# Gated linear attention: decay sums with channels on partitions instead of tokens

## The chip, the cores and the metric

The kernel runs on one core of a Trainium2 chip. The metric is the device time of one execution in microseconds (us). Before the change it is 2476.96 us, the median of three runs (2476.94 to 2478.38). The profile was taken from one more execution of 2478.13 us.

## The reference

The input is 8 sequences of 1024 rows with 512 channels. Each row passes a cross-attention stage (left alone by the change) and then a mixture of gated linear attention. Cut to what the change touches:

```python
def chunk_gla(q, k, v, gk, C=64):            # gk: per-channel log decay, <= 0
    g = jnp.cumsum(gc, axis=1)                # running sum inside a chunk of 64 rows
    g_last = g[:, -1]
    qg = qc * jnp.exp(g)
    kg = kc * jnp.exp(-g)
    A = einsum('cthd,cshd->chts', qg, kg) * tril
    o_intra = einsum('chts,cshe->cthe', A, vc)
    k_out = kc * jnp.exp(g_last[:, None] - g)
    chunk_kv = einsum('cthd,cthe->chde', k_out, vc)
    # S_next = S * exp(g_last) + chunk_kv ; o_inter = qg @ S
...
o = gla(q1, k1, v, gk1) + sum over 4 experts of gla(q2*fac_e, k2*fac_e, v, gk2*mask_e)
```

q1 and k1 are 512-channel projections, q2 is a low-rank one, k2 is a softmax over each head of 64 channels, and each row goes to one of four experts.

## The kernel before

A tile is 128 rows of a sequence; there are 64 tiles. Every engine runs one program, `step(i)`, with the instructions in the order in which they are written. In step i tile a = i is in its first stage (cross-attention), b = i-1 in its second (projections, gates, decays) and c = i-2 in its third (attention, state, output). The engines are tied by semaphores: `at(engine, s["name"], tile)` waits until the work of that name is done for that tile. `run` writes out four steps, loops over the rest in pairs, and adds two at the end.

PSUM is four pairs of banks: `pair_z` (banks 0, 1), `pair_o` (4, 2), `pair_a` (5, 6), `pair_r` (7, 3). SBUF tiles have rows (tokens) on partitions until they are turned by TensorE transposes (`turn`, L678, four transposes of 128x128).

What the change touches, for tile b unless said otherwise:

- L820 and L826 sum the log decays: `cum_mat` (L826: `cum_mat2`, masked so that only rows of the same expert count) is the left operand, the 512 channels of `gate_l` the right one. The result has rows on partitions. The sums are counted from the middle of the tile (row 63 has zero), so that exp of a sum serves q, and exp of its negative serves k.
- L576 to L582 (ScalarE) make `e1p`, `e1m`, `e2p`, `e2m` from these sums. L1186 and L1190 (VectorE) multiply q1, q2; L448 and L452 (GpSimd) multiply k1 and the softmax numerator of k2; L1231 (VectorE) puts the softmax's and the expert's factor onto k2.
- L867 and L869 sum whole half tiles per channel, eight small matmuls with `gate_l` on the left; L605 to L611 make the state's decay `dec` of them.
- L879 to L889 turn q1, k1, q2 and k2 with their decays; L615 to L622 (ScalarE) copy them to `q1_t`, `k1_t`, `q2_t`, `k2_t`. The attention products (L707) and the products with the state (L720, L728) of the next step read these.
- For tile c, L850 and L862 multiply the decayed keys (rows on partitions, `kt2`, `kt1`) with `v_e` and `v` into the state's update.

Around these stand the projections (L692 to L694, three passes each for q, k, v, `w_in`, and `low`), `routed(0)` and `routed(1)` (L728 into pair_r and pair_a), the output product (L894, L901), and on VectorE the sum `o` over experts (L1173 to L1182), the cross-attention's `x1` (L1243), and `xn_lo` (L1263), which the next step's `low` product waits for. `x1` needs `resid`, which GpSimd makes at L456 and L459 behind L439, L441, L448 and L452.

Of the kernel before, what the change touches and what calls it, by code (L numbers as in the profile page):

```python
# [26 lines left out]
P = 128  # L27
D = 512
# [18 lines left out]
def xattn_ffn(nc, x, ctx_in, lens, w_in, b_in, g_res, g_init, wq, wk, wv, wqa, wqb, wka, wkb,  # L47
# [14 lines left out]
    with stack:  # L62
# [3 lines left out]
        def sem(name):  # L66
# [85 lines left out]
        cum_mat2 = sb("cum_mat2", [P, P])  # L152
        z2_half = sb("z2_half", [P, 2, NE])
# [12 lines left out]
        e1p = sb("e1p", [P, D])  # L166
        e1m = sb("e1m", [P, D])
        e2p = sb("e2p", [P, D])
        e2m = sb("e2m", [P, D])
        dec = sb("dec", [P, 2, 2, PAIRS, SLOTS])  # L170
        dec_first = sb("dec_first", [P, 2, PAIRS, SLOTS])
        kt1 = sb("kt1", [P, 2, D])
        kt2 = sb("kt2", [P, D])
# [16 lines left out]
        ones, mean_of, mean_of_q = mask2[:, 0, :], mask2[:, 1, :], cum_mat2[:, :]  # L190
# [4 lines left out]
        scratch = [v[:, n, :].rearrange("p (c n) -> p c n", n=P) for n in range(2)] + [q2_t[:, :, :], kt2[:, :].rearrange("p (c n) -> p c n", n=P)]  # L195
# [9 lines left out]
        w_stage = [[sig, q2, q1, k1], [x1, e1p, e1m, e2p], [o, resid, q1_t[:, :, :].rearrange("p a t -> p (a t)"), k2_exp]]  # L205
        w_low = kt1[:, :, :].rearrange("p a n -> p (a n)").rearrange("p (c n) -> p c n", c=KC)
# [28 lines left out]
            gt1_made gt2_made dec_made gt1_exped gt2_exped dec_exped dec_kept  # L235
            qt1_made qt2_made k2d_made kt1_made kt2_made
# [110 lines left out]
        def _(pool):  # L347
# [59 lines left out]
            def step(i, u):  # L407
# [34 lines left out]
                if live(b):  # L442

                    at(pool, s["gt1_exped"], b)
                    at(pool, s["k1_copied"], b)
                    at(pool, s["kvd_made"], b - 2)
                    at(pool, s["k1_turned"], b - 1)
                    g.tensor_tensor(kt1[:, pb, :], k1[:, :], e1m[:, :], ALU.mult).then_inc(s["kt1_made"], 1)  # L448
                    at(pool, s["gt2_exped"], b)
                    at(pool, s["k2_exped"], b)  # L450
                    at(pool, s["kt2_made"], b - 1)
                    g.tensor_tensor(e2m[:, :], k2_exp[:, :], e2m[:, :], ALU.mult).then_inc(s["k2d_made"], 1)  # L452
# [20 lines left out]
        def _(act):  # L473
# [42 lines left out]
            def step(i, u):  # L516
                a, b, c = i, i - 1, i - 2
                pa, pb, pc = u, 1 - u, u
                if live(a):

                    moved(act, ctx_loaded, a, pa)
                    at(act, s["ctx_var"], a - 1)
                    at(act, s["o_turned"], a - 3)
                    sc.activation(ctx_bin, ctx[:, pa, :], ACT.Square, accum_out=ctx_ss[:, :]).then_inc(s["ctx_sq"], 1)
                    at(act, s["xhat_turned"], a)
                    at(act, s["w_made"], a - 1)
                    sc.copy(xhat_hi[:, :, :], bank[4][:, :].rearrange("p (c t) -> p c t", c=KC)).then_inc(s["xhat_t_made"], 1)  # L527
                if live(b):
# [14 lines left out]
                if live(b):  # L543
                    at(act, s["q1_made"], b)
                    at(act, s["qt1_made"], b - 1)
# [13 lines left out]
                    at(act, s["kt1_made"], b - 1)  # L559
# [5 lines left out]
                if live(b):  # L565
                    at(act, s["k2_made"], b)
                    at(act, s["facq_made"], b)
                    at(act, s["qt2_made"], b - 1)
# [3 lines left out]

                    at(act, s["gt1_made"], b)
                    at(act, s["q1_turned"], b - 1)
                    at(act, s["kt1_made"], b - 1)
                    sc.activation(e1p[:, :], bank[0][:, :], ACT.Exp)  # L576
                    sc.activation(e1m[:, :], bank[0][:, :], ACT.Exp, scale=-1.0).then_inc(s["gt1_exped"], 1)
                    at(act, s["gt2_made"], b)
                    at(act, s["q2_turned"], b - 1)
                    at(act, s["kt2_made"], b - 1)  # L580
                    sc.activation(e2p[:, :], bank[1][:, :], ACT.Exp)
                    sc.activation(e2m[:, :], bank[1][:, :], ACT.Exp, scale=-1.0).then_inc(s["gt2_exped"], 1)  # L582
# [17 lines left out]
                if live(b):  # L600
                    at(act, s["dec_made"], b)
                    at(act, s["state_made"], b - 2)
                    at(act, s["dec_kept"], b - 2)
                    dv = dec[:, pb, :, :, :].rearrange("p j a s -> p a j s")
                    sc.activation(dv[:, :, :, 0:1], bank[2][:, 0:2 * PAIRS].rearrange("p (a j s) -> p a j s", a=PAIRS, j=2),  # L605
                                  ACT.Exp)
                    for j in range(2):
                        last = sc.activation(dv[:, :, j, 1:SLOTS],
                                      bank[2][:, 8:8 + 2 * PAIRS * NE].rearrange("p (a j s) -> p a j s", a=PAIRS, j=2)[:, :, j, :],
                                      ACT.Exp)  # L610
                    last.then_inc(s["dec_exped"], 1)  # L611

                    at(act, s["q1_turned"], b)
                    at(act, s["o_made"], b - 1)
                    sc.copy(q1_t[:, :, :], bank[3][:, :].rearrange("p (a t) -> p a t", a=PAIRS)).then_inc(s["q1_t_made"], 1)  # L615
                    at(act, s["k1_turned"], b)
                    sc.copy(k1_t[:, :, :], bank[4][:, :].rearrange("p (a t) -> p a t", a=PAIRS)).then_inc(s["k1_t_made"], 1)
                    at(act, s["q2_turned"], b)
                    sc.copy(q2_t[:, :, :], bank[5][:, :].rearrange("p (a t) -> p a t", a=PAIRS)).then_inc(s["q2_t_made"], 1)
                    at(act, s["k2_turned"], b)  # L620
                    at(act, s["a2_made"], b - 1)
                    sc.copy(k2_t[:, :, :], bank[0][:, :].rearrange("p (a t) -> p a t", a=PAIRS)).then_inc(s["k2_t_made"], 1)  # L622
# [10 lines left out]
        def _(pe):  # L633
# [62 lines left out]
            def step(i, u):  # L696
# [78 lines left out]
                if live(c):  # L775
                    at(pe, s["a2_masked"], c)
                    attention(k1_t, q1_t, False).then_inc(s["a1_made"], 1)
                if live(b):
# [65 lines left out]
                if live(c):  # L844

                    for bk, prs, made in ((6, (0, 1), s["kv0_made"]), (5, (2, 3), s["kv1_made"])):
                        for which, pr in enumerate(prs):
                            for j in range(2):
                                hd = slice((2 * pr + j) * DK, (2 * pr + j + 1) * DK)
                                last = mm(bank[bk][rows(j), which * NE * DK:(which + 1) * NE * DK], kt2[:, hd],  # L850
# [7 lines left out]
                if live(c):  # L858
                    at(pe, s["dep_copied"], c + 2)
                    for k in range(KC):  # L860
                        for j in range(2):
                            last = mm(bank[4][rows(j), k * DK:(k + 1) * DK], kt1[:, pc, head_cols(k, j)],  # L862
                                      v[:, pc, head_cols(k, j)], start=True, stop=True)
                    last.then_inc(s["kvd_made"], 1)
                if live(b):
                    for k in range(KC):
                        mm(bank[2][:, 2 * k:2 * k + 2], gate_l[:, 0, k * P:(k + 1) * P], half_z[:, :],  # L867
                           start=True, stop=True)
                        last = mm(bank[2][:, 8 + 8 * k:16 + 8 * k], gate_l[:, 1, k * P:(k + 1) * P],  # L869
                                  z2_half[:, :, :].rearrange("p j e -> p (j e)"), start=True, stop=True)  # L870
                    last.then_inc(s["dec_made"], 1)
# [36 lines left out]
        def _(dve):  # L908
# [57 lines left out]
            then(ve.tensor_scalar(start_bias[:, 0:NT], unstarted[:, 0:NT], -1000.0, None, ALU.mult))  # L966
            ve.memset(onehot[:, :], 0.0).then_inc(s["tables_ready"], 1)
# [56 lines left out]
            def step(i, u):  # L1024
# [82 lines left out]
                if live(b):  # L1107
# [3 lines left out]
                    at(dve, s["dec_made"], b - 1)  # L1111
# [5 lines left out]
                    ve.tensor_tensor(cum_mat2[:, :], bank[6][:, P:2 * P], cum_mat[:, :], ALU.mult).then_inc(s["same_used"], 1)  # L1117
# [176 lines left out]
```

## Time and profile before

| what | value |
|---|---|
| median of 3 runs | 2476.96 us |
| profiled execution | 2478.13 us |
| span, first to last instruction | 2476.0 us |
| TensorE (PE) busy | 2398.0 us, 97% |
| VectorE (DVE) busy | 1953.2 us, 79% |
| ScalarE (ACT) busy | 1214.5 us, 49% |
| GpSimd (POOL) busy | 1079.2 us, 44% |
| mean granted TensorE clock | 0.990 |

The span is the stretch that the trace covers; some 2.1 us of the execution lie around it. Shares are averages over a start (about 90 us, where weights are prepared), a long steady part and a short end. A true f32 matmul appears as two records with a weight load before each, one for each of its two passes. Matmuls overlap in the trace, so the time that one takes in the stream is the step from its start to the next one's in the chain of waits and not its own duration.

### The profile page before, as it was taken

The page shows a single profiled execution, that of the slowest core. Times are in us where ns is not written, and L with a number is a line of the kernel's source. Part 1 is how long each engine was busy: PE and PEld are TensorE (multiplying, and loading weights), DVE is VectorE, ACT ScalarE, POOL GpSimd, SP SyncE. Part 2 cuts the span into 40 slices and gives each one's busy share as a digit, 9 for nine tenths or more (in the row PEclk, how much of TensorE's full clock was granted, in tenths as well). Part 3 has the DMA queues.
Part 4 walks back from the last instruction along what each step waited for, and adds up shares of the span by engine and source line. Part 5 has one row for each costly group of instructions (what it writes and reads, how often), then busy time and mean ns, then how long its engine had stood idle before and what let it go on. Part 6 is the DMA issues. An engine that isn't in the chain of part 4 may idle for free.

```text
span 2476.0 us, 47861 instructions
## 1 busy us (share of the span) xinstructions
PE 2398.0 (97%) x16047; PEld 1728.3 (70%) x16047; DVE 1953.2 (79%) x4332; ACT 1214.5 (49%) x2387; POOL 1079.2 (44%) x804
## 2 busy tenths in 40 slices
PE   3599999999999999999999999999999999999997
PEld 2377777777777777777777777777777777777775
DVE  6687787787787787787788788778778778778775
ACT  2254555555455455455455455455455545545542
POOL 1235435444444444444443543543544444444452
PEclk9799999999999999999999999999999999999998
DMA  4223223323323323322322322322322332332320
GB/s 130 26 38 44 26 38 42 25 38 42 30 35 42 32 33 41 42 23 40 42 24 39 42 25 39 42 25 38 42 25 38 42 28 36 42 31 34 41 17 9
DMA packets 44976, 91.09 MB, mean 37 GB/s; under 512 B 9044, under 2 KB 9140, under 8 KB 44952
## 3 DMA queue, kind: packets, MB, share of 16 engines
q1 hardware_dynamic: 39904, 89.20, 28.7%
q10 hardware_dynamic: 5048, 1.59, 0.3%
q8 instruction: 13, 0.21, 0.0%
q14 instruction: 11, 0.09, 0.0%
HBM read 57.22 MB, written 16.78 MB: 30 GB/s over the span
## 4 chain that ended last, share of the span: by engine, by line
PE 96%; DVE 3%; POOL 0%; ACT 0%; issue 0%; SPq 0%; DMA 0%; DVEq 0%; POOLq 0%
PE pair_r L692 11%; PE pair_r L694 10%; PE pair_r L693 10%; PE pair_a L707 6%; PE pair_o L713 5%; PE pair_a L850 5%; PE pair_o L894 5%; PE pair_o L901 4%; PE pair_o L720 3%; PE pair_z L820 3%; PE pair_z L826 3%; PE pair_a L728 3%; PE pair_o L867 2%; PE pair_r L728 2%; PE pair_a L680 2%; PE pair_o L869 2%
## 5 line engine op out<-in xcount | busy, mean ns | idle before, releaser
L439 POOL TENSOR_TENSOR o<-o,g_silu 128x512 f32<-128x512 f32 x64 | 101.4, 1584 | 770.7 <-ACT o_n L586 770.7
L416 POOL TENSOR_TENSOR rs_a<-var_a,minus_half 128x2 f32<-128x2 f32 x64 | 45.0, 704 | 457.4 <-DVE var_a L1075 457.4
L594 ACT ACTIVATE v_e<-pair_r,onehot_rs 128x512 f32<-128x512 f32 x256 | 155.0, 689 | 128.8 <-PE pair_a L850 128.8
L1231 DVE SCALAR_TENSOR_TENSOR kt<-e2m,fac,k_rec 128x512 f32<-128x512 f32 x64 | 109.1, 1705 | 74.4 <-POOL e2m L452 74.4
L707 PEld LDWEIGHTS pair_a<-q_t,k_t 64*128 64x128 f32 x2048 | 124.3, 187 | 53.4 <-issue 49.4
L707 PE MATMUL pair_a<-q_t,k_t 64*128 64x128 f32 x2048 | 148.7, 285 | 1.9 <-DVE pair_a L1038 1.4
L465 POOL TENSOR_TENSOR state<-state,dec 128x1280 f32<-128x1280 f32 x64 | 149.0, 2328 | 2.4 <-DVE state L1236 2.4
L421 POOL TENSOR_TENSOR state<-state,dec_first 128x1280 f32<-128x1280 f32 x64 | 149.4, 2334 | 0.3
L527 ACT CAST xhat_hi<-pair_o 128x512 fp32r<-128x512 f32 x64 | 37.4, 585 | 226.1 <-PE pair_o L680 226.1
L599 ACT COPY o_t<-pair_a 128x512 f32<-128x512 f32 x64 | 37.4, 585 | 224.2 <-PE pair_a L680 224.2
L1263 DVE TENSOR_TENSOR xn_lo<-pair_z,xn_hi 128x512 fp32r<-128x512 f32 x64 | 44.3, 692 | 125.0 <-ACT xn_hi L627 125.0
L713 PEld LDWEIGHTS pair_o<-v,att 128*128 128x128 f32 x1024 | 120.7, 194 | 25.2 <-issue 23.6
L713 PE MATMUL pair_o<-v,att 128*128 128x64 f32 x1024 | 129.6, 280 | 1.4 <-DVE att L1094 1.4
L850 PE MATMUL pair_a<-v_e,kt 128*64 128x256 f32 x1024 | 125.6, 388 | 3.3 <-DVE o L1182 3.3
L692 PE MATMUL pair_r<-wv_hi,xn_hi 128*128 128x512 f32 x256 | 126.7, 495 | 0.0
L1147 DVE SCALAR_TENSOR_TENSOR gate_l<-gate_l,pair_z 128x1024 f32<-128x1024 f32 x64 | 78.1, 1221 | 60.0 <-ACT gate_l L557 60.0
L850 PEld LDWEIGHTS pair_a<-v_e,kt 128*64 128x64 f32 x1024 | 68.1, 137 | 79.4 <-issue 47.9
L894 PE MATMUL pair_o<-wo_s,o_t 128*128 128x512 f32 x256 | 121.9, 599 | 0.7 <-ACT o_t L599 0.7
L901 PE MATMUL pair_o<-wo_s,o_t 128*128 128x512 f32 x256 | 120.4, 593 | 0.0
L452 POOL TENSOR_TENSOR e2m<-k_exp,e2m 128x512 f32<-128x512 f32 x64 | 111.7, 1745 | 0.0
L692 PE MATMUL pair_r<-wq_hi,xn_hi 128*128 128x512 f32 x256 | 111.4, 435 | 0.0
L692 PE MATMUL pair_r<-w_in_hi,xhat_hi 128*128 128x512 f32 x256 | 109.3, 427 | 0.0
(370 smaller groups left out, 7535.1 us busy)
## 6 DMA issues: line engine op xcount, KB each, us to landing
ctx<-in_ctx SPq DMA_DIRECT2D x64, 512.0 KB, 3.6
xs<-in_x SPq DMA_DIRECT2D x64, 256.0 KB, 3.7
depool_last<-depool SPq DMA_DIRECT2D x64, 256.0 KB, 11.1
out<-x_late SPq DMA_DIRECT2D x64, 256.0 KB, 2.0
ctx<-in_L_xattn_W_in SPq DMA_DIRECT2D x1, 1024.0 KB, 6.6
wo_s<-in_L_ffn_Wo SPq DMA_DIRECT2D x4, 256.0 KB, 9.2
q<-in_L_ffn_Wq SPq DMA_DIRECT2D x2, 256.0 KB, 10.6
b_in_s<-in_L_xattn_b_in ACTq DMA_DIRECT2D x1, 256.0 KB
```

What stands on the lines that cost most here:

```text
L421: g.tensor_tensor(state[:, :, :, :], state[:, :, :, :], dec_first[:, pc, :, :].unsqueeze(3).to_broadcast([P, PAIRS, SLOTS, DK]), ALU.mult) ...
L465: g.tensor_tensor(state[:, :, :, :], state[:, :, :, :], dec[:, pc, 1, :, :].unsqueeze(3).to_broadcast([P, PAIRS, SLOTS, DK]), ALU.mult).th ...
L594: last = sc.mul(v_e[:, e, :], bank[3][:, :], onehot_rs[:, e:e + 1])
L692: mm(dst, x_hi[:, k, :], w_hi[:, k, :], start=(k == 0), stop=False)
L693: mm(dst, x_hi[:, k, :], w_lo[:, k, :], start=False, stop=False)
L694: return mm(dst, x_lo[:, k, :], w_hi[:, k, :], start=False, stop=(k == KC - 1))
L707: last = mm(pair_a[:, j, pr * P:(pr + 1) * P], kt[rows(j), pr, :], qt[rows(j), pr, :], start=first and pr == 0, stop=not first, skip_group ...
L713: mm(pair_o[:, j, pr * DK:(pr + 1) * DK], att1[:, j, pr, :], v[:, pc, head_cols(pr, j)], start=(pr == 0), stop=False, skip_group_check=True)
L728: last = mm(pair[:, j, :].rearrange("p (e a d) -> p a e d", e=NE, a=2)[:, pr % 2], q2_t[rows(j), pr, :], state[rows(j), pr, 1:SLOTS, :], s ...
L850: last = mm(bank[bk][rows(j), which * NE * DK:(which + 1) * NE * DK], kt2[:, hd], v_e[:, :, hd], start=True, stop=True)
L894: mm(bank[2][:, :], o_t[:, k, :], wo_s[:, k, :], start=(k == 0), stop=False)
L901: last = mm(bank[2][:, :], o_t[:, k, :], wo_s[:, k, :], start=False, stop=(k == KC - 1))
```

## The change

The left and right operands of the decay sums change places: `gate_l` (128 rows x 128 channels, four of them) is on the left, `cum_mat` on the right, so that the sums come out with channels on partitions. For the routed part the eight columns of `z2_half` are appended to `cum_mat2`, so that a matmul of 136 columns gives the running sums and the half tiles' sums. For the dense part column 63 of `cum_mat1`, whose running sum is always zero, is replaced by the sum of the first half; ScalarE writes ones there after it has copied the half sums to `dec`. The eight small matmuls go.

q1, k1, q2 and k2 are turned without decay, and VectorE multiplies the turned tiles, read from PSUM, by the exponentials (`decayed`). k2's two factors are put together on VectorE (`k2_fac`) and multiplied on by GpSimd (`k2s_made`). Since the state's update needs decayed keys with rows on partitions, the decayed k1 and k2 are turned back in the next step (`kt_turned`) and copied by ScalarE (`kt`).

```diff
+        cum_mat1 = sb("cum_mat1", [P, P])
-        cum_mat2 = sb("cum_mat2", [P, P])
-        z2_half = sb("z2_half", [P, 2, NE])
+        cum_mat2 = sb("cum_mat2", [P, P + 2 * NE])
+        z2_half = cum_mat2[:, P:P + 2 * NE].rearrange("p (j e) -> p j e", j=2)
...
@@ GpSimd, behind o_rs of tile c
-                    g.tensor_tensor(kt1[:, pb, :], k1[:, :], e1m[:, :], ALU.mult).then_inc(s["kt1_made"], 1)
...
-                    g.tensor_tensor(e2m[:, :], k2_exp[:, :], e2m[:, :], ALU.mult).then_inc(s["k2d_made"], 1)
+                    at(pool, s["k2_faced"], b)
+                    g.tensor_tensor(heads(k2_exp[:, :]), heads(k2_exp[:, :]), over_heads(k2_fac[:, :]),
+                                    ALU.mult).then_inc(s["k2s_made"], 1)
@@ ScalarE
+                if live(c):
+                    at(act, s["kt_turned"], c)
+                    at(act, s["kvd_made"], c - 1)
+                    sc.copy(kt[:, :, :], pair_z[:, :, :]).then_inc(s["kt_made"], 1)
...
+                    at(act, s["gt3_made"], b)
...
+                    for n in range(2):
+                        sc.activation(e2[:, n, 3, :], bank[6][:, 0:P], ACT.Exp, scale=1.0 - 2.0 * n)
+                    sc.activation(dv[:, 3, :, 1:SLOTS], bank[6][:, P:P + 2 * NE].rearrange("p (j e) -> p j e", j=2),
+                                  ACT.Exp).then_inc(s["gt3_exped"], 1)
+                    sums2 = bank[1][:, 0:3 * (P + 2 * NE)].rearrange("p (a n) -> p a n", a=3)
+                    at(act, s["gt2_made"], b)
+                    for n in range(2):
+                        sc.activation(e2[:, n, 0:3, :], sums2[:, :, 0:P], ACT.Exp, scale=1.0 - 2.0 * n)
+                    for j in range(2):
+                        last = sc.activation(dv[:, 0:3, j, 1:SLOTS], sums2[:, :, P + NE * j:P + NE * (j + 1)], ACT.Exp)
+                    last.then_inc(s["gt2_exped"], 1)
                     at(act, s["gt1_made"], b)
-                    sc.activation(e1p[:, :], bank[0][:, :], ACT.Exp)
-                    sc.activation(e1m[:, :], bank[0][:, :], ACT.Exp, scale=-1.0).then_inc(s["gt1_exped"], 1)
...
+                    sc.copy(dv[:, :, :, 0], e1[:, 0, :, :].rearrange("p a (j t) -> p a j t", j=2)[:, :, :, 63]).then_inc(s["dec_copied"], 1)
+                    sc.copy(e1[:, :, :, 63], triu[:, P - 1:P].unsqueeze(2).to_broadcast([P, 2, PAIRS])).then_inc(s["dec_exped"], 1)
...
-                    sc.copy(q1_t[:, :, :], bank[3][:, :].rearrange("p (a t) -> p a t", a=PAIRS)).then_inc(s["q1_t_made"], 1)
@@ TensorE, ahead of attention(k1_t, q1_t) of tile c
+                    turn(0, k1_t[:, :, :].rearrange("p a t -> p (a t)"))
+                    turn(1, k2_t[:, :, :].rearrange("p a t -> p (a t)")).then_inc(s["kt_turned"], 1)
@@ TensorE, the sums
-                    mm(bank[0][:, :], cum_mat[:, :], gate_l[:, 0, :], start=True, stop=True).then_inc(s["gt1_made"], 1)
+                    at(pe, s["q2_copied"], b)
+                    mm(bank[6][:, 0:P + 2 * NE], gate_l[:, 1, 3 * P:4 * P], cum_mat2[:, :], start=True, stop=True).then_inc(s["gt3_made"], 1)
+                    for k in range(3):
+                        last = mm(bank[1][:, k * (P + 2 * NE):(k + 1) * (P + 2 * NE)], gate_l[:, 1, k * P:(k + 1) * P],
+                                  cum_mat2[:, :], start=True, stop=True)
+                    last.then_inc(s["gt2_made"], 1)
+                    for k in range(KC):
+                        last = mm(bank[0][:, k * P:(k + 1) * P], gate_l[:, 0, k * P:(k + 1) * P], cum_mat1[:, :],
+                                  start=True, stop=True)
+                    last.then_inc(s["gt1_made"], 1)
...
+                    at(pe, s["gt3_exped"], c + 1)
                     routed(1, pair_a).then_inc(s["o_made"], 1)
-                    mm(bank[1][:, :], cum_mat2[:, :], gate_l[:, 1, :], start=True, stop=True).then_inc(s["gt2_made"], 1)
@@ VectorE, behind state_added of tile c (q2, k2) and behind x1_var of tile a (q1, k1)
+                def decayed(dst, bk, e, n, made):
+                    return ve.tensor_tensor(dst[:, :, :], bank[bk][:, :].rearrange("p (a t) -> p a t", a=PAIRS), e[:, n, :, :],
+                                            ALU.mult).then_inc(made, 1)
...
+                    decayed(q2_t, 5, e2, 0, s["q2_t_made"])
...
+                    decayed(k2_t, 0, e2, 1, s["k2_t_made"])
...
+                    decayed(q1_t, 3, e1, 0, s["q1_t_made"])
...
+                    decayed(k1_t, 4, e1, 1, s["k1_t_made"])
```

On TensorE, the sums and `routed`. The first excerpt is before, in the loop: L728 is `routed`, L820 and L826 are the sums, the L692 behind them is the first product of v.

```order
L728 MATMUL pair_r<-state,q_t 128x4x64 [waits k1_copied,q1_copied]
L728 MATMUL pair_r<-state,q_t 128x4x64 x3
L820 MATMUL pair_z<-gate_l,cum_mat 128x512 [waits l_made]
L728 MATMUL pair_a<-state,q_t 128x4x64 [waits k2_subbed,q2_copied]
L728 MATMUL pair_a<-state,q_t 128x4x64 x3
L826 MATMUL pair_z<-gate_l,cum_mat 128x512
L263 ISA
L692 MATMUL pair_r<-wv_hi,xn_hi 128x512 [waits k1_copied,o_sum]
```

The second is the same place after the change, whose line numbers differ: L718 is `routed`, L814 to L820 the sums, L682 the first product of v.

```order
L718 MATMUL pair_r<-state,q_t 128x4x64 [waits k1_copied,q1_copied]
L718 MATMUL pair_r<-state,q_t 128x4x64 x3
L814 MATMUL pair_a<-cum_mat,gate_l 128x136 [waits q2_copied,l_made]
L816 MATMUL pair_z<-cum_mat,gate_l 128x136 x3
L820 MATMUL pair_z<-cum_mat,gate_l 128x128 x4
L718 MATMUL pair_a<-state,q_t 128x4x64 [waits gt3_exped,k2_subbed,q2_copied]
L718 MATMUL pair_a<-state,q_t 128x4x64 x3
L262 ISA
L682 MATMUL pair_r<-wv_hi,xn_hi 128x512 [waits k1_copied,o_sum]
```

All eight products of the sums now stand ahead of `routed(1)`, which has a new wait for ScalarE (`gt3_exped`), since the first of them borrows a bank of pair_a.

On VectorE, from `o_n` to `xn_lo`, before:

```order
L1225 TENSOR_TENSOR o_n<-o,o_rs 128x512 [waits o_turned,o_summed,o_rs_made,o_gated_made]
L1231 SCALAR_TENSOR_TENSOR kt<-e2m,fac,k_rec 128x512 [waits kv1_made,k2_reced,k2d_made]
L1236 TENSOR_TENSOR state<-state,pair_o 128x4x64 [waits kvd_made]
L1243 SCALAR_TENSOR_TENSOR x<-pair_r,rs_a,resid 128x512 [waits x1_moved,xn_turned,resid_made,w_made]
L1246 BN_STATS stat<-x 128x6 [waits x1_made]
L1250 MEMSET idle 128x1 [waits x1_var,x1_stats]
L1251 BN_AGGR mv<-stat 128x2
L1254 TENSOR_SCALAR var<-mv 128x1 [waits x1_rs,x1_mean]
L1258 ISA [waits state_first,dec_exped]
L1258 TENSOR_SCALAR dec_first<-dec,keep 128x20
L1263 TENSOR_TENSOR xn_lo<-pair_z,xn_hi 128x512 [waits xn_hi_made]
```

And after the change, where L1222 is `decayed`:

```order
L1212 TENSOR_TENSOR o_n<-o,o_rs 128x512 [waits o_turned,o_summed,o_rs_made,o_gated_made]
L1217 TENSOR_TENSOR state<-state,pair_o 128x4x64 [waits kvd_made]
L1222 TENSOR_TENSOR q_t<-pair_a,e 128x512 [waits o_made,gt2_exped,q2_turned]
L1222 TENSOR_TENSOR k_t<-pair_z,e 128x512 [waits kt_turned,k2_turned]
L1238 SCALAR_TENSOR_TENSOR x<-pair_r,rs_a,resid 128x512 [waits x1_moved,xn_turned,resid_made,w_made]
L1241 BN_STATS stat<-x 128x6 [waits x1_made]
L1246 BN_AGGR mv<-stat 128x2
L1249 TENSOR_SCALAR var<-mv 128x1 [waits x1_rs,x1_mean]
L1222 TENSOR_TENSOR q_t<-pair_r,e 128x512 [waits o_base_made,dec_exped,q1_turned]
L1222 TENSOR_TENSOR k_t<-pair_o,e 128x512 [waits k1_turned]
L1258 TENSOR_SCALAR dec_first<-dec,keep 128x20
L1263 TENSOR_TENSOR xn_lo<-pair_z,xn_hi 128x512 [waits xn_hi_made]
```

The multiplication of k2 at L1231 is gone from in front of `state_added`, and four products that wait for TensorE's turns stand around `x1`.

## Rows read from the trace of the kernel before

**Rows 1.** The page: its first line, and the busy time of each engine.

```profile
span 2476.0 us, 47861 instructions
...
PE 2398.0 (97%) x16047; PEld 1728.3 (70%) x16047; DVE 1953.2 (79%) x4332; ACT 1214.5 (49%) x2387; POOL 1079.2 (44%) x804
```

**Rows 2.** Busy time by engine in a stretch; PEclk is the granted clock.

```profile
128.00:1233.00 1105.00, 1105.00 (x7446) 798.60 (x7446) 889.01 (x1981) 563.70 (x1110) 501.56 (x360) 1.00 0.30 36
```

**Rows 3.** The chain of waits in one tile: start us, us in the chain, piece.

```profile
1099.68 1.05 PE pair_z L820 x2
1100.74 1.06 PE pair_a L728 x8
1101.81 1.06 PE pair_z L826 x2
1102.86 0.23 PE pair_r L692
...
1105.65 0.86 PE pair_o L843 x2
...
1108.39 0.43 PE pair_r L692
...
1111.97 0.31 PE pair_o L867 x2
1112.28 0.23 PE pair_o L869 x2
...
1113.85 0.49 PE pair_a L680 x4
...
1116.09 1.72 PE pair_o L894 x4
1117.81 0.44 PE pair_z L680 x4
...
1121.06 0.32 PE pair_o L692
1121.38 0.12 PE pair_o L693
```

**Rows 4.** Weight loads by line: busy us, mean ns, idle before.

```profile
L692 PEld LDWEIGHTS pair_o<-low_hi,xn_hi 128*128 128x128 f32 x256 | 48.0, 187 | 9.3 <-DVE xn_lo L1263 1.8
```

**Rows 5.** ACT in the same tile: start us, us, instruction [idle before].

```profile
1097.36 0.30 ACT L564 ACTIVATE decay_w<-decay_w 128x128 f32<-128x128 f32 x1
...
1099.49 0.63 ACT L571 ACTIVATE k_exp<-k_exp 128x512 f32<-128x512 f32 x1 [1.26 <-DVE k_exp L1155]
...
1104.73 0.63 ACT L586 ACTIVATE o_n<-o 128x512 f32<-128x512 f32 x1 [0.74 <-DVE o L1182]
```

**Rows 6.** DVE in the same tile.

```profile
1101.93 0.48 DVE L1173 TENSOR_SCALAR o<-pair_a,onehot_late 128x256 f32<-128x256 f32 x1
...
1105.81 0.68 DVE L1195 TENSOR_REDUCE o_ss<-o_n 128x8 f32<-128x512 f32 x1
...
1109.71 0.88 DVE L1225 TENSOR_TENSOR o_n<-o,o_rs 128x512 f32<-128x512 f32 x1
...
1114.74 0.75 DVE L1243 SCALAR_TENSOR_TENSOR x<-pair_r,rs_a,resid 128x512 f32<-128x512 f32 x1 [0.89 <-issue]
...
1116.66 0.23 DVE L1258 TENSOR_SCALAR dec_first<-dec,keep 128x20 f32<-128x20 f32 x1
1118.90 0.69 DVE L1263 TENSOR_TENSOR xn_lo<-pair_z,xn_hi 128x512 fp32r<-128x512 f32 x1 [2.00 <-ACT xn_hi L627]
```

**Rows 7.** POOL in the same tile.

```profile
1105.44 1.59 POOL L439 TENSOR_TENSOR o<-o,g_silu 128x512 f32<-128x512 f32 x1 [11.79 <-ACT o_n L586]
...
1108.75 1.30 POOL L448 TENSOR_TENSOR kt<-k,e1m 128x512 f32<-128x512 f32 x1
1110.00 1.74 POOL L452 TENSOR_TENSOR e2m<-k_exp,e2m 128x512 f32<-128x512 f32 x1
...
1113.05 1.60 POOL L459 TENSOR_TENSOR resid<-resid,xs 128x512 f32<-128x512 f32 x1
```

More of the change, by code:

```diff
@@ L165, in xattn_ffn @@
         k2_rec = sb("k2_rec", [P, H])
[L166 to L169, printed above, removed]
+        k2_fac = sb("k2_fac", [P, H])
+        e1, e2 = (sb(n, [P, 2, PAIRS, P]) for n in ("e1", "e2"))
         dec = sb("dec", [P, 2, 2, PAIRS, SLOTS])
         dec_first = sb("dec_first", [P, 2, PAIRS, SLOTS])
-        kt1 = sb("kt1", [P, 2, D])
-        kt2 = sb("kt2", [P, D])
+        kt = sb("kt", [P, 2, D])
         q1_t = sb("q1_t", [P, PAIRS, P])
@@ L188, in xattn_ffn @@
         ctx_bin = o_n[:, :].bitcast(BF16)
-        ones, mean_of, mean_of_q = mask2[:, 0, :], mask2[:, 1, :], cum_mat2[:, :]
+        ones, mean_of, mean_of_q = mask2[:, 0, :], mask2[:, 1, :], cum_mat2[:, 0:P]
         lens_rows = in_past[:, :].bitcast(I32)
@@ L193, in xattn_ffn @@
         w_z_rows = gate_l
-        scratch = [v[:, n, :].rearrange("p (c n) -> p c n", n=P) for n in range(2)] + [q2_t[:, :, :], kt2[:, :].rearrange("p (c n) -> p c n", n=P)]
+        scratch = [v[:, n, :].rearrange("p (c n) -> p c n", n=P) for n in range(2)] + [q2_t[:, :, :], k2_t[:, :, :]]
         lens_i = lens_rows[0:NCOL, :]
@@ L204, in xattn_ffn @@
         hi_no = scratch[1][:, 3, 0:NCOL]
-        w_stage = [[sig, q2, q1, k1], [x1, e1p, e1m, e2p], [o, resid, q1_t[:, :, :].rearrange("p a t -> p (a t)"), k2_exp]]
-        w_low = kt1[:, :, :].rearrange("p a n -> p (a n)").rearrange("p (c n) -> p c n", c=KC)
+        e_rows = [e[:, n, :, :].rearrange("p a t -> p (a t)") for e, n in ((e1, 0), (e1, 1), (e2, 0))]
+        w_stage = [[sig, q2, q1, k1], [x1, *e_rows], [o, resid, q1_t[:, :, :].rearrange("p a t -> p (a t)"), k2_exp]]
+        w_low = kt[:, :, :].rearrange("p a n -> p (a n)").rearrange("p (c n) -> p c n", c=KC)
         w_in_rows = ctx[:, :, :].rearrange("p a n -> p (a n)").rearrange("p (c n) -> p c n", c=KC)
@@ new lines, in step @@
+                    for j in range(2):
+                        last = sc.activation(dv[:, 0:3, j, 1:SLOTS], sums2[:, :, P + NE * j:P + NE * (j + 1)], ACT.Exp)
+                    last.then_inc(s["gt2_exped"], 1)
+                    at(act, s["gt1_made"], b)
+                    at(act, s["k1_t_made"], b - 1)
+                    for n in range(2):
+                        last = sc.activation(e1[:, n, :, :], bank[0][:, :].rearrange("p (a t) -> p a t", a=PAIRS), ACT.Exp,
+                                             scale=1.0 - 2.0 * n)
@@ L844, in step @@
                 if live(c):
+                    at(pe, s["kt_made"], c)
+                    if live(b):
+                        at(pe, s["gt3_exped"], b)
                     for bk, prs, made in ((6, (0, 1), s["kv0_made"]), (5, (2, 3), s["kv1_made"])):
@@ L849, in step @@
                                 hd = slice((2 * pr + j) * DK, (2 * pr + j + 1) * DK)
-                                last = mm(bank[bk][rows(j), which * NE * DK:(which + 1) * NE * DK], kt2[:, hd],
+                                last = mm(bank[bk][rows(j), which * NE * DK:(which + 1) * NE * DK], kt[:, 1, hd],
                                           v_e[:, :, hd], start=True, stop=True)
@@ L861, in step @@
                         for j in range(2):
-                            last = mm(bank[4][rows(j), k * DK:(k + 1) * DK], kt1[:, pc, head_cols(k, j)],
+                            last = mm(bank[4][rows(j), k * DK:(k + 1) * DK], kt[:, 0, head_cols(k, j)],
                                       v[:, pc, head_cols(k, j)], start=True, stop=True)
                     last.then_inc(s["kvd_made"], 1)
[L865 to L871, printed above, removed]
                 if live(c):
@@ L966, in _ @@
             then(ve.tensor_scalar(start_bias[:, 0:NT], unstarted[:, 0:NT], -1000.0, None, ALU.mult))
+            then(ve.tensor_copy(cum_mat1[:, :], cum_mat[:, :]))
+            then(ve.tensor_copy(cum_mat1[:, 63:64], half_z[:, 0:1]))
             ve.memset(onehot[:, :], 0.0).then_inc(s["tables_ready"], 1)
```

109 lines of the change are left out of this document (36 added, 73 removed).

## The prediction

> **What bounds the kernel now.** I read the busy times first: TensorE is busy for 2398.0 of 2476.0 us, no other engine for more than 79% [rows 1]. A share is an average, so the table by stretches comes next: over 1105 us of the steady part TensorE is busy for all 1105.00, at a granted clock of 1.00, the higher of its two levels (2.4 GHz), while VectorE has 216 us free [rows 2]. So in the steady part nothing that another engine does is waited for, and a change is worth what it takes out of TensorE's stream, if it puts no wait in. For that I read the chain of waits through one tile, where the time of a piece is the step to the next start [rows 3], and then the other engines in the same tile, to see how late each value may come [rows 5 to 7]. All clock readings below are of that tile.
>
> **TensorE, what goes.** The sums at L820 and L826 take 1.05 and 1.06 us. The eight small products begin at 1111.97 and the turn of `o_n` behind them at 1113.85: 1.88 us. Together 3.99 us for a tile [rows 3].
>
> **TensorE, what comes.**
>
> 1. Eight products in two passes each, 16 passes, every one with its own weights. A pass costs the longer of its stream and its weight load, if the load lies under the pass before. Stream: L843 takes 0.86 us for two passes of 512 columns, so 128 columns take 0.107 us and 136 columns 0.114. Load: from 1112.28 to 1113.85 the small products, which stream almost nothing, make 14 passes with the same left operand, 0.112 each [rows 3]. Eight passes of 136 columns at 0.114 and eight of 128 at 0.112 are 1.81 us. From below 16 x 0.107 = 1.72. From above I take the `low` product, one pass for each full-size load and 260 columns, at 0.12 us: 1.92.
> 2. Entering that block from `routed(0)`, whose operands have 64 rows: L820 pays 1.05 - 0.86 = 0.19 us there now, and its successor will too.
> 3. Leaving `routed(1)` for v's products: today L826 lies between, and v's first piece is 0.23 us. The `w_in` product that follows another shape starts with 0.43 [rows 3]. So +0.20.
> 4. The eight turns back of k1 and k2: four transposes are 0.44 us (the turn at 1117.81), so 0.88. There is no second shape change, since `attention` follows turns either way.
> 5. The turn of `o_n` now follows the `kvd` products itself. The small products' first piece pays 0.31 - 0.22 = 0.09 for that and the turn pays 0.49 against 0.44 [rows 3]. Between 0 and 0.20 more; I take 0.05.
>
> Sum of what comes: 1.81 + 0.19 + 0.20 + 0.88 + 0.05 = 3.13 us. The four turns of q and k stay, in another order. Net 3.13 - 3.99 = -0.86 us a tile.
>
> The table of the sums costs VectorE two copies in the prologue; I price them at nothing, since they come before TensorE's weight means are there; without that cover they are two small instructions once, well under 1 us.
>
> **Do the values come in time?** The new stream from the start of the sums, 1099.68: sums until 1101.68, `routed(1)` until 1102.74 (1.06), v until 1105.73 (2.79 now, +0.20), then L843 until 1106.59, L850 and the rest until `kvd` ends at 1112.05 (6.32 from L843's start, as now), five turns until 1114.35, the first half of the output product until 1116.07, `x1`'s turn, and `low` 3.25 us later, as now, at 1119.32 [rows 3].
>
> - `gt3_exped`, in front of `routed(1)`, with the output product's whole chain behind it. The first product is there at 1100.10, when ScalarE has just finished `k_exp` (1099.49 + 0.63). Three exponentials of at most 0.30 each, the price of one of 128x128, end at 1101.0 [rows 5]; needed at 1101.68: 0.7 us to spare.
> - The sum `o` over experts. `routed(1)` ends at 1102.74 instead of 1101.81, so its VectorE part starts 0.92 later than now, at 1102.85 [rows 6]. Everything behind it moves by that: `o_sq` starts at 1105.65 instead of 1104.73 [rows 5], so `o` is whole by then; L850 needs it at 1106.59.
> - `o_n`. `o_sq` ends at 1106.28. From `o_ss` to `o_n` VectorE needs 1109.71 - 1105.81 = 3.90 now [rows 6], and a small product (`k2_fac`) more, say 0.2; the two products of q that stood ahead are gone. So `o_n` runs from about 1110.4 to 1111.3, and is needed at 1112.05.
> - The turn of k2 needs GpSimd's product, which will start 1.30 - 0.92 = 0.38 earlier than L452 did, since L448's 1.30 us go, so at about 1109.6, and takes L452's 1.74 [rows 7]: 1111.4, needed at 1113.0.
> - `x1`. `resid` ended at 1114.65 (1113.05 + 1.60); now 1114.65 + 0.92 - 1.30 = 1114.27 [rows 7]. VectorE has lost L1231 there and has two products from PSUM instead, of 0.69 us each as `xn_lo`, the second behind the turn of k2 at 1113.47, so until 1114.4. `x1` then ends at 1115.2 and is needed at 1116.07: 0.9 to spare, where it had 2.3 (1115.49 against 1117.81).
> - `xn_lo`. From `x1`'s start to the end of `dec_first` are 2.15 us now [rows 6]; with two more products 3.5, so 1117.9. `xn_lo` takes 0.69 and ends at 1118.6; `low` needs it at 1119.32: 0.7 to spare.
> - ScalarE's copy of the keys that were turned back comes ahead of `up_hi`. It has the size of two `k_exp` (0.63 each, [rows 5]), 1.3 us, and starts as the turns end; `up_hi`'s input comes one `attention` (3.25 - 0.44 - 1.72 = 1.09 us [rows 3]) and three transposes (0.33) later, and the small exponential `l_exp` stands between. So `up_hi` may start some 0.3 late; the twelve products of q that TensorE does next, 2.8 us like v's, hide that.
>
> Nothing is late by these rows, though less is to spare than now. VectorE loses two products and L1231 and gains four and a small one, so its total stays where it was; ScalarE and GpSimd have half their time free.
>
> **The sum.** TensorE's gain holds for nearly all of the 64 tiles; at the start and the end, where it waits for others, about one tile's worth is lost: 63 x 0.86 = 54 us. Against the profiled execution, 2478.13 - 54 = 2424. That execution is 1.2 us above the median of the runs, so I predict 2423 us. With the pass from 0.107 to 0.12 us the net is -0.95 to -0.75, and with the shape changes 0.15 either way -1.10 to -0.60: 69 to 38 us, 2408 to 2439.
>
> **The rivals.**
>
> *The load doesn't hide (slower).* All 16 passes stream 107 ns or more behind a load of 128x128 that the trace lists at 187 ns [rows 4]. If TensorE can't load the next weights while the same rows are streaming, a pass is load and stream together, 0.112 + 0.108 = 0.22, 16 of them 3.52, and the tile gets 3.52 + 0.19 + 0.20 + 0.88 + 0.05 - 3.99 = +0.85 us: 2477 + 54 = 2531. It decides from a pass of 0.113 + 0.86/16 = 0.167 us on. For it: the sums so far had long streams, and the small ones no stream to speak of. Against it: `low` loads 128x128 for each 260 columns and steps by 0.12 us.
>
> The Trainium skill states it, in TensorE: Matmul & The Clock Gate, Part 3 (What overlaps and what doesn't): a weight load overlaps running matmuls only if it goes to another group of rows. By that rule the time would be this rival's 2531; the trace disagrees, since `low` uses all 128 rows on both sides and steps by 0.12 us, less than its load's 187 ns alone.
>
> *A wait takes the place.* The tightest chain starts at `routed(1)`, goes over `o`, ScalarE, and four GpSimd instructions to `x1` and `xn_lo`, with 0.7 us to spare. If GpSimd's product with a broadcast factor takes twice L452's 1.74, `x1` and with it `xn_lo` come 1.7 later, TensorE waits for about 1.0 and the gain is gone. Half of that, 0.9 more on GpSimd, leaves a wait of 0.2 to 0.4: -0.5 us a tile, 2446. For it: L452 takes 1.74 where L448, the same shape, takes 1.30, so GpSimd's prices vary. Against it: each step was priced at the dearer row.
>
> *It is hidden anyway.* If other engines set the end, taking work from TensorE moves nothing: 2477. Against it: 1105.00 of 1105.00 us.
>
> **Chances.** The forecast (2408 to 2439) 0.76; a wait that leaves part of the gain (2440 to 2470) 0.10; no change, by either way, 0.05; load not hidden or a wait over the gain 0.09. A difference of 0.2%, 5 us, is about what a measurement of this kernel can tell. Faster by more is 0.76 + 0.10 = 0.86, the same 0.05, slower 0.09. The range from 2406 to 2455 holds the forecast and half of the second case, 0.81.
>
> **What would show it.** The 16 passes should step by 0.11 to 0.12 us and the block end 2.0 us after `routed(0)`; at 0.17 or more the load rival is right. `routed(1)` should follow without idle time, v's first piece should be near 0.43, eight transposes should stand ahead of the second `attention` with 0.88. A tile should take 36.0 us and TensorE be busy in all of the steady part. I am wrong if rows with TensorE waiting for VectorE's `x`, `xn_lo` or `o_n`, or for ScalarE's `e`, appear once in each tile.

## The result and the profile after

The changed kernel takes 2517.78 us (median, 2516.79 to 2517.92) against 2477.1 us of the kernel before on the same chip: 1.0162 times as long, with a 95% interval of 1.0145 to 1.018. It is slower by 41 us where I forecast 2423.

The page of the changed kernel, its first line and the busy times, answers to [rows 1]:

```profile
span 2515.0 us, 48060 instructions
...
PE 2363.8 (94%) x16303; PEld 1736.6 (69%) x16303; DVE 2073.9 (82%) x4462; ACT 1174.1 (47%) x2451; POOL 932.8 (37%) x740
```

TensorE is busy for 34 us less than before, VectorE for 121 us more, though I had its work unchanged. The same stretch as [rows 2], with the columns of that row:

```profile
128.00:1233.00 1105.00, 1071.19 (x7435) 789.37 (x7434) 928.82 (x2008) 538.10 (x1128) 423.61 (x323) 1.00 0.29 35
```

TensorE now stands for 34 of the 1105 us, at the same granted clock of 1.00. So less work arrived, and a wait came with it. The list of TensorE's waits (line waited for, total us, times, longest) has one that comes in nearly each tile:

```profile
PE pair_o L682 <- DVE x_late L1268: 71.4, 62, 1.2
```

71.4 us in 62 tiles are 1.15 us a tile, in front of the `low` product, for `x_late`. The chain of waits through one tile, answering to [rows 3]:

```profile
1097.82 1.00 DVE dec_first L1258
...
1099.54 0.38 DVE xn_lo L1263
...
1100.14 0.69 DVE x_late L1268
...
1100.97 0.36 PE pair_o L682
...
1103.14 0.93 PE pair_z L670 x8
...
1117.35 0.43 PE pair_a L814 x2
1117.78 0.69 PE pair_z L816 x6
1118.47 0.89 PE pair_z L820 x8
1119.36 1.06 PE pair_a L718 x8
1120.43 0.43 PE pair_r L682
...
1123.40 1.09 PE pair_o L845 x2
...
1138.47 0.36 PE pair_o L682
```

From below: the eight products of the sums take 0.43, 0.69 and 0.89 us, together 2.01; v starts with 0.43; the eight turns back take 0.93. All that is as forecast. L845 (L843 before) takes 1.09 where it took 0.86 [rows 3]. A tile takes 37.50 us (1100.97 to 1138.47). From above: the chain leaves TensorE and goes through `dec_first`, `xn_lo` and `x_late`. VectorE in the same tile, answering to [rows 6]:

```profile
1096.61 0.69 DVE L1222 TENSOR_TENSOR q_t<-pair_r,e 128x512 f32<-128x512 f32 x1
1097.22 0.68 DVE L1222 TENSOR_TENSOR k_t<-pair_o,e 128x512 f32<-128x512 f32 x1
1097.82 1.81 DVE L1258 TENSOR_SCALAR dec_first<-dec,keep 128x20 f32<-128x20 f32 x1
1099.54 0.68 DVE L1263 TENSOR_TENSOR xn_lo<-pair_z,xn_hi 128x512 fp32r<-128x512 f32 x1
1100.14 0.68 DVE L1268 TENSOR_TENSOR x_late<-pair_o,x_late 128x512 f32<-128x512 f32 x1
...
1122.62 0.69 DVE L1175 TENSOR_TENSOR o<-o,pair_o 128x512 f32<-128x512 f32 x1
...
1128.26 1.64 DVE L1212 TENSOR_TENSOR o_n<-o,o_rs 128x512 f32<-128x512 f32 x1
```

`dec_first`, 128x20 numbers, takes 1.81 us; before it took 0.23 [rows 6]. `o_n` takes 1.64 where it took 0.88. GpSimd at these times, answering to [rows 7]:

```profile
1097.26 2.33 POOL L458 TENSOR_TENSOR state<-state,dec 128x1280 f32<-128x1280 f32 x1
...
1127.05 1.05 POOL L444 TENSOR_TENSOR k_exp<-k_exp,k_fac 128x512 f32<-128x512 f32 x1
1128.06 1.29 POOL L449 TENSOR_TENSOR resid<-depool,g_init_s 128x512 f32<-128x512 f32 x1
```

GpSimd's product of the state runs from 1097.26 to 1099.59, and `dec_first`, begun in its midst, ends at 1099.63. `o_n` ends 0.55 us behind L449 (1129.35). Neither shows a wait for a semaphore: the profile has no idle time in front of either, and the instructions themselves are long. Before, `dec_first` ended at 1116.89 [rows 6], ahead of the state's product, which in the kernel before is L465:

```profile
1117.28 2.33 POOL L465 TENSOR_TENSOR state<-state,dec 128x1280 f32<-128x1280 f32 x1
```

The two products of q and k that the change puts in front of it moved it by 1.2 us, into that product.

### The profile page after: what moved, and what is told of

Its sections match the earlier page's. It is cut to its first block, busy times and chain, and to the rows that moved or that the text cites. A ratio compares the mean times of both kernels' runs of the same rounds, so it can differ in the third digit from the quotient of the medians.

```text
span 2515.0 us, 48060 instructions
## 1 busy us (share of the span) xinstructions
PE 2363.8 (94%) x16303; PEld 1736.6 (69%) x16303; DVE 2073.9 (82%) x4462; ACT 1174.1 (47%) x2451; POOL 932.8 (37%) x740
## 4 chain that ended last, share of the span: by engine, by line
PE 78%; DVE 13%; issue 8%; DVEq 0%; POOL 0%; ACT 0%; SPq 0%; DMA 0%; POOLq 0%; ACTq 0%
PE pair_r L682 11%; PE pair_r L684 9%; PE pair_r L683 9%; PE pair_o L703 5%; PE pair_a L855 5%; DVE k_t L1222 3%; PE pair_a L697 3%; PE pair_a L670 3%; PE pair_o L845 3%; PE pair_o L710 3%; PE pair_a L718 3%; DVE dec_first L1258 2%; PE pair_z L670 2%; PE pair_r L718 2%; PE pair_z L820 2%
## 5 line engine op out<-in xcount | busy, mean ns | idle before, releaser
L438 POOL TENSOR_TENSOR o<-o,g_silu 128x512 f32<-128x512 f32 x64 | 81.5, 1273 | 883.5 <-ACT o_n L599 883.5
L682 PE MATMUL pair_o<-low_hi,xn_hi 128*128 128x260 f32 x256 | 77.1, 301 | 74.1 <-DVE x_late L1268 71.4
L617 ACT CAST xn_hi<-pair_z 128x512 fp32r<-128x512 f32 x64 | 37.4, 585 | 217.3 <-PE pair_z L670 217.3
L599 ACT ACTIVATE o_n<-o 128x512 f32<-128x512 f32 x64 | 40.3, 630 | 161.4 <-DVE o L1175 161.4
L1258 DVE TENSOR_SCALAR dec_first<-dec,keep 128x20 f32<-128x20 f32 x64 | 112.5, 1758 | 0.0
L454 POOL TENSOR_TENSOR rs<-var,minus_half 128x1 f32<-128x1 f32 x64 | 35.7, 558 | 204.8 <-DVE var L1249 204.8
L682 PE MATMUL pair_r<-wq_hi,xn_hi 128*128 128x512 f32 x256 | 111.5, 436 | 0.0
L682 PE MATMUL pair_r<-w_in_hi,xhat_hi 128*128 128x512 f32 x256 | 108.7, 425 | 0.0
```

What stands on the lines that cost most here:

```text
L682: mm(dst, x_hi[:, k, :], w_hi[:, k, :], start=(k == 0), stop=False)
L1258: ve.tensor_scalar(dec_first[:, pb, :, :], dec[:, pb, 0, :, :], keep[:, bass.ds(b, 1)], None, ALU.mult).then_inc(s["dec_kept"], 1)
```

## Experiments

Theory A: while GpSimd's state product runs, `dec_first` cannot get at its data and stands until the product ends; all behind it on VectorE stands too, and `x_late` frees the bank that the `low` product writes. Theory B: VectorE simply has too much between `x1` and `x_late`. Theory C: `dec_first` is slow in itself, since `dec` is written in another way now. L numbers are of the changed kernel unless said otherwise.

**GpSimd's order alone.** The state's product before the small power for `rs2`:

```diff
-                    at(pool, s["x1_var"], a)
-                    g.tensor_tensor(rs2[:, pa:pa + 1], var2[:, :], minus_half[:, 0:1], ALU.pow).then_inc(s["x1_rs"], 1)
                 if live(c):
                     at(pool, s["state_added"], c)
                     g.tensor_tensor(state[:, :, :, :], state[:, :, :, :], ...
+                if live(a):
+                    at(pool, s["x1_var"], a)
+                    g.tensor_tensor(rs2[:, pa:pa + 1], var2[:, :], minus_half[:, 0:1], ALU.pow).then_inc(s["x1_rs"], 1)
```

> The changed kernel with GpSimd's two last steps exchanged: the state's product (L458) before rs2's small power (L454), so that it runs in the 3.2 us in which GpSimd waits for var now. VectorE's and TensorE's programs are untouched. Theory A (GpSimd's state product holds a path to SBUF that dec_first needs, so dec_first waits for its end): dec_first takes 0.24 us and not 1.76, xn_lo and x_late come 1.5 us sooner, the wait of 1.15 us a tile in front of the low product goes, 62 x 1.15 = 71 us, so 2447 us (2440 to 2460). Theory B (VectorE has too much between x1 and x_late, whatever runs beside it, the two products of q1 and k1 above all): nothing changes, 2518 us (2505 to 2525).

Measured: 2442.34 us, 0.9859 of before (0.9843 to 0.9876). GpSimd and VectorE in one tile of it, and TensorE's stretch:

```profile
1100.65 2.32 POOL L456 TENSOR_TENSOR state<-state,dec 128x1280 f32<-128x1280 f32 x1
1103.90 0.56 POOL L461 TENSOR_TENSOR rs<-var,minus_half 128x1 f32<-128x1 f32 x1 [0.93 <-DVE var L1250]
```

```profile
1104.99 0.23 DVE L1259 TENSOR_SCALAR dec_first<-dec,keep 128x20 f32<-128x20 f32 x1
1105.12 0.69 DVE L1264 TENSOR_TENSOR xn_lo<-pair_z,xn_hi 128x512 fp32r<-128x512 f32 x1
1105.93 0.69 DVE L1269 TENSOR_TENSOR x_late<-pair_o,x_late 128x512 f32<-128x512 f32 x1
```

```profile
128.00:1233.00 1105.00, 1104.61 (x7678) 815.01 (x7677) 918.16 (x2077) 554.82 (x1159) 437.72 (x334) 1.00 0.30 37
```

The state's product ends at 1102.97; `dec_first` comes at 1104.99 and takes 0.23 us. TensorE stands for 0.4 us of 1105 instead of 34. Nothing in VectorE's program was changed, so B and C are out for this loss: 75 us, where the list of waits said 71. Of VectorE's 121 us more, 86 are gone with it (2073.9 to 1987.9). `o_n` still takes 1.64 us in this run, so its stand beside L449 is not what TensorE lost by.

**VectorE's place alone.** `dec_first` in front of the product of q2:

```diff
+                    at(dve, s["dec_exped"], b)
+                    at(dve, s["state_first"], b - 2)
+                    ve.tensor_scalar(dec_first[:, pb, :, :], dec[:, pb, 0, :, :], keep[:, bass.ds(b, 1)], None, ALU.mult)...
                     at(dve, s["q2_turned"], b)
...
                     decayed(k1_t, 4, e1, 1, s["k1_t_made"])
-                    at(dve, s["state_first"], b - 2)
-                    ve.tensor_scalar(dec_first[:, pb, :, :], dec[:, pb, 0, :, :], keep[:, bass.ds(b, 1)], None, ALU.mult)...
```

> The changed kernel with dec_first moved on VectorE from behind the products of q1 and k1 to in front of the product of q2, where VectorE waits for a turn anyway; GpSimd's program is untouched. Theory A (dec_first only waits for GpSimd's state product): it meets only the rest of resid's sum there and ends as the turn of q2 does; the wait in front of the low product goes: 2447 us (2440 to 2460). Theory C (dec_first is slow in itself here, since its source is written in another way now): it takes 1.8 us at the new place as well, the products of q2 and k2 and x1 come 1.1 us later, some 0.3 us of which TensorE waits for: 2465 us. Theory B (too much work on VectorE, wherever it stands): 2500 us or more.

Measured: 2442.25 us, 0.9861 of before (0.9845 to 0.9878). VectorE and GpSimd in one tile:

```profile
1098.51 0.73 DVE L1228 TENSOR_SCALAR dec_first<-dec,keep 128x20 f32<-128x20 f32 x1
1099.26 0.69 DVE L1222 TENSOR_TENSOR q_t<-pair_a,e 128x512 f32<-128x512 f32 x1
```

```profile
1097.60 1.60 POOL L452 TENSOR_TENSOR resid<-resid,xs 128x512 f32<-128x512 f32 x1
```

`dec_first` met the end of another GpSimd instruction here, and again ended with it: 1099.24 against 1099.20. It cost 0.73 us in a place where VectorE would have waited for the turn of q2 anyway. C wanted 1.8 us.

**The size of the suspected blocker.** GpSimd's state product over two of four head pairs (the decay of the rest is left out):

```diff
-                    g.tensor_tensor(state[:, :, :, :], state[:, :, :, :],
-                                    dec[:, pc, 1, :, :].unsqueeze(3).to_broadcast([P, PAIRS, SLOTS, DK]),
+                    g.tensor_tensor(state[:, 0:2, :, :], state[:, 0:2, :, :],
+                                    dec[:, pc, 1, 0:2, :].unsqueeze(3).to_broadcast([P, 2, SLOTS, DK]),
```

> The changed kernel with GpSimd's state product (L458) over two of the four head pairs, so 1.17 us and not 2.33; the decay of the other half of the state is left out. Nothing else moves. Theory A: dec_first ends when GpSimd's product ends, whatever its length, so its duration falls from 1.76 by 1.17 to about 0.6 us, and with 0.6 the low product waits for nothing: 2447 us. Theory B and C: dec_first stays at 1.8 us and the time at 2518 us.

Measured in one run: 2451.56 us, 5 us above what theory A gave and 66 under the changed kernel. The two instructions:

```profile
1108.04 0.73 DVE L1258 TENSOR_SCALAR dec_first<-dec,keep 128x20 f32<-128x20 f32 x1
```

```profile
1107.49 1.26 POOL L458 TENSOR_TENSOR state<-state,dec 128x640 f32<-128x640 f32 x1
```

The product ends at 1108.75, `dec_first` at 1108.77. Its end follows GpSimd's, whatever the length of that product.

**The exchange without the change.** The same exchange on GpSimd in the kernel before.

> Control: the kernel before with the same exchange on GpSimd (state product before rs2's power). There dec_first takes 0.24 us and TensorE waits for nothing in the steady part, so by every theory the exchange has nothing to give back: 2477 us, within 3. If it were worth something by itself (an earlier state, say), this would be faster, and the gain of the first run could not be put down to dec_first.

Measured: 2477.51 us, 1.0002 of before (0.9992 to 1.0011). The exchange gives nothing by itself.

**The collision without the change.** In the kernel before, two reductions ahead of `dec_first`:

```diff
+                    for n in range(2):
+                        ve.tensor_reduce(dump[:, n, :], heads(gate_l[:, n, :]), AX.X, ALU.add)
                     at(dve, s["dec_exped"], b)
                     at(dve, s["state_first"], b - 2)
                     ve.tensor_scalar(dec_first[:, pb, :, :], ...
```

> The kernel before with two reductions of gate_l (128x512, SBUF only, results unused) on VectorE ahead of dec_first: as much work as the two products that the change puts there, and nothing else of the change. Theory A: dec_first starts at about 1117.9 on the clock of the rows of before, inside GpSimd's state product (1117.28 to 1119.61), and takes 1.7 us instead of 0.24, while the reductions take 0.68 each beside the same product; x_late then ends at about 1121.0, just as the low product wants it: 2477 to 2484 us. Theory C (dec_first is slow only with the change's way of writing dec): 0.24 us and 2477 us. The row of dec_first decides, not the time.

Measured: 2475.09 us, 0.9994 of before (0.9984 to 1.0003). VectorE and GpSimd in one tile (L1258 are the reductions, L1261 `dec_first`):

```profile
1116.95 1.27 DVE L1258 TENSOR_REDUCE dump<-gate_l 128x8 f32<-128x512 f32 x2
1118.13 1.86 DVE L1261 TENSOR_SCALAR dec_first<-dec,keep 128x20 f32<-128x20 f32 x1
1119.91 0.68 DVE L1266 TENSOR_TENSOR xn_lo<-pair_z,xn_hi 128x512 fp32r<-128x512 f32 x1
1120.52 0.67 DVE L1271 TENSOR_TENSOR x_late<-pair_o,x_late 128x512 f32<-128x512 f32 x1
```

```profile
1117.64 2.33 POOL L466 TENSOR_TENSOR state<-state,dec 128x1280 f32<-128x1280 f32 x1
```

With nothing else of the change, `dec_first` takes 1.86 us and ends at 1119.99, as GpSimd's product does (1119.97). The reductions, which also read SBUF, ran beside the start of that product at their usual 0.68 us each. The time didn't move: `x_late` ended at 1121.19, and TensorE began `low` at 1121.46 without a wait. So the collision costs nothing as such. What the changed kernel has less of is time before `low`: here `low` starts 4.4 us after `var` (1117.03); in the first experiment, where TensorE waits for next to nothing, it starts 3.2 us after `var` (1103.82, `low` at 1106.98). From the end of `var` to the end of `x_late` are 4.2 us both here and in the changed kernel, which is in time here and late there.

**The second loss.** L845's 0.23 us. For this line (weight loads and products taken together) the changed kernel lists idle time until `o` is whole, 60 times (us, times); the kernel before lists none of it for L843:

```profile
  DVE o L1175: 23.4, 60
```

The dense part's sums behind `routed(1)`:

```diff
-                    for k in range(KC):
-                        last = mm(bank[0][:, k * P:(k + 1) * P], gate_l[:, 0, k * P:(k + 1) * P], cum_mat1[:, :], ...
-                    last.then_inc(s["gt1_made"], 1)
...
                     routed(1, pair_a).then_inc(s["o_made"], 1)
                 if live(b):
+                    for k in range(KC):
+                        last = mm(bank[0][:, k * P:(k + 1) * P], gate_l[:, 0, k * P:(k + 1) * P], cum_mat1[:, :], ...
+                    last.then_inc(s["gt1_made"], 1)
```

> The changed kernel with the dense part's four sums (L819 to L822, 0.89 us) moved behind routed(1), so that routed(1) and the sum o over experts come 0.9 us sooner; dec_first still meets GpSimd's state product. In the changed kernel L845 takes 1.09 us in the chain where it took 0.86, and it and not L855 holds the wait for o. Theory A with this second term (0.23 us a tile lost at L845 since o is ready just as TensorE gets there): L845 returns to 0.86, the wait of 1.15 us in front of the low product stays, 62 x 0.23 = 14 us: 2504 us (2498 to 2510). If the late o was what made x_late late as well (theory D), the wait in front of low goes too: about 2440 us. If L845's excess is a matter of the shape before it, nothing: 2518 us.

Measured: 2502.73 us, 1.0103 of before (1.0087 to 1.0118). One piece of its chain, and its wait list:

```profile
1117.84 0.86 PE pair_o L845 x2
```

```profile
PE pair_o L682 <- DVE x_late L1268: 71.4, 62, 1.2
```

L845 is back at 0.86 us, its idle time for `o` is gone, the run is 15 us shorter than the changed kernel, and the wait for `x_late` is untouched: two separate losses, so the late `o` was not what made `x_late` late.

**Both repairs.** The edits of the first and the last experiment together.

> Both repairs: state product before rs2's power on GpSimd, and the dense part's sums behind routed(1). Theory A with the second term: 2442 - 14 = 2428 us (2422 to 2434), a tile of 36.1 us, close to the 36.0 that TensorE's own sum gave. If the two losses share a cause: 2442 us.

Measured: 2426.16 us, 0.9794 of before (0.9781 to 0.9807), 92 us under the changed kernel. Its chain in one tile (L698 is `attention`, L815 to L827 the sums, L719 `routed(1)`), and its stretch:

```profile
1098.87 1.09 PE pair_a L698 x16
...
1116.30 0.43 PE pair_a L815 x2
1116.73 0.69 PE pair_z L817 x6
1117.42 1.14 PE pair_a L719 x8
1118.56 1.09 PE pair_z L827 x8
...
1122.44 0.86 PE pair_o L846 x2
...
1134.96 1.08 PE pair_a L698 x15
```

```profile
128.00:1233.00 1105.00, 1104.96 (x7713) 824.36 (x7713) 923.67 (x2086) 564.51 (x1170) 441.55 (x336) 1.00 0.30 36
```

A tile takes 36.09 us, and TensorE has no wait left in the steady part.

## Why the prediction was wrong

- **TensorE's sum** was right. The sums took 2.01 us (I had 2.00), v's first piece 0.43, the eight turns 0.93 (0.88). With both losses repaired, which takes another order than the one I priced, the kernel takes 2426 us; I said 2423. The load rival is out: a pass of 128 columns steps by 0.89/8 = 0.11 us. The Trainium skill's sentence on weight loads in TensorE: Matmul & The Clock Gate, Part 3, does not hold for these products either: the trace lists a full-height load of L820 at 192 ns in the mean, and its passes, full-height as well, step by 0.11 us.
- **The step that failed** is that of `xn_lo`: "From `x1`'s start to the end of `dec_first` are 2.15 us now [rows 6]; with two more products 3.5". I carried `dec_first`'s 0.23 us along to a later time without asking what ran beside it there. It took 1.81 us, because it stood until GpSimd's state product ended; with that product out of its way it took 0.23 and 75 us came back. That product, beginning just behind `rs2`'s power, was in none of my rows.
- In the same step I asked only when `low` needs `xn_lo`. It also waits for `x_late` of the tile two before its own (`res_made`), which comes one product later on VectorE. So the 0.7 us to spare were for the wrong instruction. That omission alone would have cost next to nothing: in the first experiment `x_late` keeps its place and TensorE stands for 0.4 of 1105 us. With `dec_first` long, the loss was 1.15 us a tile, more than the gain of 0.86.
- **The sum `o`**: it came 0.9 us later, as worked out, but I held it against L850. The kernel has the wait for `o_sum` in front of L843 already (L845 after the change), one matmul earlier. There I had `o` whole by 1105.65 and L843 starting at 1105.73: 0.1 us to spare and not 0.9, and L845 lost 0.23 us.
- `gt3_exped`, `o_n`, the turn of k2 and `x1` cost no wait in the steady part, as worked out. But `o_n` ended at 1129.90 where its turn begins at 1129.95: the 0.7 us that I had to spare there were gone, as it stood beside L449. VectorE's total did not stay where it was. GpSimd's product for k2 took 1.05 us and not 1.74.
- **The account** of a tile: -0.86 forecast, +1.15 for `x_late`, +0.23 at L845, some +0.2 in the turns and the first `low` piece, together +0.7; measured 41/63 = +0.65.
- **The rivals.** "A wait takes the place" had the right kind and the right victim, TensorE in front of `low`; its mechanism (GpSimd's k2 product twice as long) was wrong, and with it its price, 2446. I gave slower 0.09. A last chain with 0.7 us to spare, three added instructions on it and no look at the neighbour deserved more.

What showed the mechanism beforehand stood in the profile of before, on the page's list of costly groups (mean ns of one after the bar):

```profile
L1231 DVE SCALAR_TENSOR_TENSOR kt<-e2m,fac,k_rec 128x512 f32<-128x512 f32 x64 | 109.1, 1705 | 74.4 <-POOL e2m L452 74.4
```

1705 ns for 128x512, where `xn_lo`, of that size, takes 690. In the tile of the rows it began at 1111.78 and ended at 1113.52, 0.55 us behind GpSimd's L456, as `o_n` ends 0.55 us behind L449 after the change:

```profile
1111.71 1.26 POOL L456 TENSOR_TENSOR resid<-depool,g_init_s 128x512 f32<-128x512 f32 x1
```

And L452's 1.74 us, which I took for GpSimd's price, may have held a wait in the other direction, for `o_n`, which had begun before it and ended at 1110.59 [rows 6, 7]. No run here tests that: the product in its place takes 1.05 us in the changed kernel, but it reads a small factor instead of a second full tile.

The Trainium skill has the rule, in SBUF — State Buffer, Who interferes with whom: VectorE and GpSimd share a pair of ports under an exclusive lock; a `tensor_scalar` between SBUF operands can use both ports and then contends, a VectorE instruction with two SBUF inputs contends with a GpSimd instruction that reads SBUF, and whichever was issued first keeps the pair for its whole length, while reductions never contend. The trace agrees: `dec_first` (1.81 us for 0.23) and `o_n` (1.64) waited to the end of GpSimd's instruction, the reductions beside it took 0.68 us as always. I had not weighed it. One instruction, `k_fac`, did not wait; it is shown at the end.

## What to carry to other kernels

A short VectorE instruction has the duration of its row only at the time of its row. When a change moves one, lay GpSimd's timeline beside its new place; one that reads and writes SBUF alone can cost what is left of the GpSimd instruction that it meets, and an exchange in either engine's order can take all of it back (here 75 us). And for each instruction that must not wait, list every semaphore that it waits for, as the listing of its engine's order prints them, and hold the latest against it, not only the one that the argument is about.

## What was not expected of the hardware

A VectorE `tensor_scalar` of 128x20 stood for up to 1.6 us beside a GpSimd product, and its end followed the product's within 0.04 us in four kernels (2.33, 1.60, 1.26 us long and 2.33 in the kernel before with reductions). Products with a PSUM operand (`k_t` at 1097.22, 0.68 us beside the state product) and reductions (0.68) were not held.

Not every pair collides. In one tile of the changed kernel:

```profile
1124.73 0.63 DVE L1183 TENSOR_SCALAR o_var<-o_ss 128x8 f32<-128x8 f32 x1
1126.22 0.23 DVE L1191 TENSOR_SCALAR k_fac<-k_rec,fac 128x8 f32<-128x8 f32 x1
```

```profile
1124.06 1.27 POOL L438 TENSOR_TENSOR o<-o,g_silu 128x512 f32<-128x512 f32 x1 [13.65 <-ACT o_n L599]
1125.44 1.64 POOL L440 TENSOR_TENSOR o_rs<-o_var,minus_half 128x8 f32<-128x8 f32 x1
```

`o_var` ends at 1125.36, 0.03 us behind L438 (1125.33), as `dec_first` does behind the state's product. `k_fac`, of the same size and kind, begins in the midst of GpSimd's power L440 and takes 0.23 us. What sets the power apart from the products stays open.
